# Softmax weight folded into each inner product, diagonals by relu pick by pick instead of by head

## The diff under test

The softmax weight becomes the scalar operand of the inner product, which had the constant 1.0 there; `inner` then holds weight x inner product, one column for each of the tile's 64 picks, for two tiles. As the weight is positive, relu can come after it: ACT makes each diagonal with Relu in place of Copy. `vals`, its instruction and `f_val` are gone. ACT waits for each pick on `f_in`. ACT and PE take the picks of head h at position h, not h-1, and `exps` goes ahead of the diagonals of head 6.

```diff
@@ scalar: tile @@
-                    for h in range(1, HEADS + 1):
+                    for h in range(HEADS):
...
-                        act.wait_ge(f_val, t * HEADS + h)
-                        for k in range(TOPK):
-                            j = (h - 1) * TOPK + k
+                        if look and h == 6:
+                            exps(t + 1)
+                        for j in range(h * TOPK, (h + 1) * TOPK):
+                            act.wait_ge(f_in, t * PICKS + j + 1)
                             if not static(t) or t * PICKS + j >= DSLOTS:
                                 act.wait_ge(f_pe, t * PICKS + j - DSLOTS + 1)
-                            act.activation(dg[:, j % DSLOTS, 0:R], ident[0:R, 0:R], ACT.Copy,
-                                           scale=vals[:, (h - 1) % 2, k:k + 1]).then_inc(f_dg, 1)
-                        if look and h == 6:
-                            exps(t + 1)
+                            act.activation(dg[:, j % DSLOTS, 0:R], ident[0:R, 0:R], ACT.Relu,
+                                           scale=inner[:, s, j:j + 1]).then_inc(f_dg, 1)
@@ vector: tile @@
+                    if not static(t) or t >= 2:
+                        dve.wait_ge(f_dg, (t - 1) * PICKS)
...
-                            dve.scalar_tensor_tensor(junk[:, j % 2, :], ring[j % RING][:, 0:D], 1.0, xc[:, s, :],
-                                                     ALU.mult, ALU.mult, accum_out=inner[:, h % 2, k:k + 1])\
-                               .then_inc(f_in, 1)
-                        dve.wait_ge(f_in, t * PICKS + (h + 1) * TOPK)
...
-                        dve.scalar_tensor_tensor(vals[:, h % 2, :], inner[:, h % 2, :], 0.0, prob[:, s, h, :],
-                                                 ALU.max, ALU.mult).then_inc(f_val, 1)
+                            dve.scalar_tensor_tensor(junk[:, j % 2, :], ring[j % RING][:, 0:D], prob[:, s, h, k:k + 1],
+                                                     xc[:, s, :], ALU.mult, ALU.mult,
+                                                     accum_out=inner[:, s, j:j + 1]).then_inc(f_in, 1)
@@ tensor: tile @@
-                    for h in range(1, HEADS + 1):
+                    for h in range(HEADS):
...
-                        if look and h <= 4:
+                        if look and 1 <= h <= 4:
...
-                        for k in range(TOPK):
-                            j = (h - 1) * TOPK + k
+                        for j in range(h * TOPK, (h + 1) * TOPK):
```

More of the change, by code:

```diff
@@ L626, in gnn_peer_kernel @@
         f_m, f_top, f_fin, f_e, f_idx = (sem(n) for n in ("f_m", "f_top", "f_fin", "f_e", "f_idx"))
-        f_in, f_val, f_dg, f_pe, f_o = (sem(n) for n in ("f_in", "f_val", "f_dg", "f_pe", "f_o"))
+        f_in, f_dg, f_pe, f_o = (sem(n) for n in ("f_in", "f_dg", "f_pe", "f_o"))
         f_m2, f_rc, f_prob, f_xc, f_xr = (sem(n) for n in ("f_m2", "f_rc", "f_prob", "f_xc", "f_xr"))
@@ L675, in gnn_peer_kernel @@
         idx = small(2 * PICKS, i32).rearrange("p (s j) -> p s j", s=2)
-        inner = small(2 * TOPK).rearrange("p (s k) -> p s k", s=2)
-        vals = small(2 * TOPK).rearrange("p (s k) -> p s k", s=2)
+        inner = small(2 * PICKS).rearrange("p (s j) -> p s j", s=2)
         comb = small(D)
@@ L1008, in tile @@
                             need(dve, f_in, t * PICKS + j - 1)
-                            dve.scalar_tensor_tensor(junk[:, j % 2, :], ring[j % RING][:, 0:D], 1.0, xc[:, s, :],
-                                                     ALU.mult, ALU.mult, accum_out=inner[:, h % 2, k:k + 1])\
-                               .then_inc(f_in, 1)
-                        dve.wait_ge(f_in, t * PICKS + (h + 1) * TOPK)
-                        if not static(t) or t * HEADS + h >= 2:
-                            dve.wait_ge(f_dg, (t * HEADS + h - 1) * TOPK)
-                        dve.scalar_tensor_tensor(vals[:, h % 2, :], inner[:, h % 2, :], 0.0, prob[:, s, h, :],
-                                                 ALU.max, ALU.mult).then_inc(f_val, 1)
+                            dve.scalar_tensor_tensor(junk[:, j % 2, :], ring[j % RING][:, 0:D], prob[:, s, h, k:k + 1],
+                                                     xc[:, s, :], ALU.mult, ALU.mult,
+                                                     accum_out=inner[:, s, j:j + 1]).then_inc(f_in, 1)
                         if look and 1 <= h <= 4:
```

## What the kernel has to compute

```python
scores, best = lax.top_k(all_scores, TOP_K)
indices = jnp.take_along_axis(all_idx, best, axis=-1)
w_d = w_down[indices]
w_u = w_up[indices]
inner = jnp.einsum('bd,bhkd->bhk', x, w_d)
vals = jax.nn.relu(inner) * jax.nn.softmax(scores, axis=-1)
out = jnp.einsum('bhk,bhkd->bd', vals, w_u)
```

## The kernel as it stood

| | us |
|---|---|
| median of 3 runs (2054.61 to 2060.59) | 2054.99 |
| the profiled execution, its own time | 2055.98 |
| its span, first to last instruction | 2054.2 |
| busy: PE / DVE / ACT / POOL | 1786.1 / 1472.6 / 1078.8 / 1373.2 |
| mean granted TensorE clock | 0.946 |

### Profiler output for the unedited kernel

The page is one execution under the profiler, slowest core; times in us unless marked ns, Lnnn a source line. Parts: engine busy times, 40 slices in busy tenths (PEclk is TensorE's granted clock), DMA queues, the critical chain, the costliest instruction groups (busy, mean ns, idle before and its releaser), DMA issues.

```text
span 2054.2 us, 26744 instructions
## 1 busy us (share of the span) xinstructions
PE 1786.1 (87%) x5262; PEld 837.6 (41%) x5262; DVE 1472.6 (72%) x3926; ACT 1078.8 (53%) x1779; POOL 1373.2 (67%) x1186
## 2 busy tenths in 40 slices
PE   7759999999999999995869897979797979798877
PEld 3324444444444444442434343535353535353432
DVE  6856888888887888884366776767676777676854
ACT  1167998998999999895113232323232323232221
POOL 2075888888888888883055777767676767676774
PEclk9979999999999999998889999999898999899998
DMA  9785888888888888885067999999999999998997
GB/s 347 267 295 129 166 171 168 168 170 168 170 168 170 172 166 171 168 168 81 31 251 274 357 347 358 347 342 364 344 344 338 329 348 345 344 346 328 390 389 276
DMA packets 177597, 527.71 MB, mean 257 GB/s; under 512 B 22142, under 2 KB 33278, under 8 KB 176096
## 3 DMA queue, kind: packets, MB, share of 16 engines
q0 software_dynamic: 145600, 475.08, 76.2%
q1 hardware_dynamic: 29488, 47.25, 6.6%
q10 hardware_dynamic: 2416, 4.46, 0.6%
HBM read 465.94 MB, written 60.76 MB: 256 GB/s over the span
## 4 chain that ended last, share of the span: by engine, by line
PE 30%; DVE 10%; issue 6%; DMA 4%; ACT 1%; POOL 1%; DVEq 0%; POOLq 0%; ACTq 0%; SPq 0%
PE bank L1144 16%; PE bank L1040 4%; PE bank L1087 4%; PE bank L1099 4%; DMA wide<-in_w_du,w 4%; DVE wide L1009 2%; DVE wide L912 1%; POOL wide L747 1%; DVE w L963 1%; DVE wide L970 1%; DVE wide L968 1%; DVE w L971 1%; PE bank L1034 1%; DVE w L958 1%; DMA wide<-agg_d 1%
## 5 line engine op out<-in xcount | busy, mean ns | idle before, releaser
L747 POOL DMA_INDIRECT wide<-in_w_du,w x620 | 670.3, 1081 | 375.2 <-PE bank L1144 149.9
L1144 PE MATMUL bank<-wide 128*128 128x512 f32 x1240 | 578.4, 625 | 94.4 <-ACT wide L869 94.4
L604 PE MATMUL bank<-w,wide 128*128 128x512 f32 x1360 | 621.2, 600 | 0.0
L1009 DVE SCALAR_TENSOR_TENSOR wide<-wide 128x512 f32<-128x512 f32 x620 | 405.6, 694 | 168.1 <-DMA wide<-in_w_du,w 158.4
L1144 PEld LDWEIGHTS bank<-wide 128*128 128x128 f32 x1240 | 245.0, 200 | 415.8 <-issue 276.0
L604 PEld LDWEIGHTS bank<-w,wide 128*128 128x128 f32 x1360 | 245.3, 190 | 308.1 <-issue 307.9
L464 POOL DMA_INDIRECT agg_d<-wide x170 | 289.6, 1704 | 68.0 <-issue 26.5
L869 ACT ACTIVATE wide<-ident,w 128x128 f32<-128x128 f32 x640 | 212.8, 393 | 210.8 <-DVE w L1016 117.3
L450 POOL DMA_INDIRECT wide<-P_d,wide x170 | 204.9, 1205 | 135.8 <-DVE wide L536 84.9
L561 DVE SCALAR_TENSOR_TENSOR wide<-wide 128x1024 f32<-128x1024 f32 (+1 forms) x174 | 209.1, 1201 | 63.0 <-ACT wide L494 62.8
L491 ACT ACTIVATE wide<-wide 128x1024 f32<-128x1024 f32 (+1 forms) x174 | 179.3, 1031 | 95.6 <-DVE wide L522 89.1
(11 more groups left out here) (114 smaller groups left out, 1606.7 us busy)
## 6 DMA issues: line engine op xcount, KB each, us to landing
wide<-in_dst_row SPq DMA_DIRECT2D x10, 1088.0 KB, 10.6
wide<-in_w_du,w POOLq DMA_INDIRECT x620, 6.2
agg_d<-wide POOLq DMA_DIRECT2D x22, 256.0 KB, 18.2
wide<-in_ea_t SPq DMA_DIRECT2D x85, 64.0 KB, 3.3
wide<-in_x SPq DMA_DIRECT2D x20, 256.0 KB, 6.7
wide<-agg_d SPq DMA_DIRECT2D x20, 256.0 KB, 4.2
w1a<-in_W SPq DMA_DIRECT2D x4, 1024.0 KB, 11.5
wide<-P_d,wide POOLq DMA_INDIRECT x170, 4.4
```

Of the source, the lines that this page charges most:

```text
L604: last = pe.matmul(Wb[t % 2][0:R, :], hT[:, t % 2, k, 0:R], w2[:, k, :], start=(k == 0), stop=(k == KC - 1))
L747: pool.indirect_dma_start(out=ring[k], out_offset=None, in_=w_du, in_offset=bass.IndirectOffsetOnAxis(ap=idx[:, s, j:j + 1], axis=0), boun ...
L1009: dve.scalar_tensor_tensor(junk[:, j % 2, :], ring[j % RING][:, 0:D], 1.0, xc[:, s, :], ALU.mult, ALU.mult, accum_out=inner[:, h % 2, k:k ...
L1144: pe.matmul(banks[s][0:R, :], dg[:, j % DSLOTS, 0:R], ring[j % RING][:, D:2 * D], start=(j == 0), stop=(j == PICKS - 1)).then_inc(f_pe, 1)
```

## Expected

Ring slots freed too late were taken to bound the kernel. Seven periods x 6.7 = 47, plus 1, 8.3, 1.3 and 7.5, give 65.1; 2055.98 - 65.1 - 1.0 = 1990 us, forecast 1980 to 1998, 8-in-10 range 1972 to 2018.

## Timing with the edit

New time over old: 0.973, so faster.

| | before | after |
|---|---|---|
| median (4 runs each), us | 2057.79 | 2003.14 |
| lowest to highest | 2054.61 to 2060.79 | 2002.06 to 2004.74 |
| span of the profiled execution | 2054.2 | 2002.4 |
| N6 to N6, mean of seven | 101.1 | 95.9 |

The ratio is 0.973, with an interval of 0.971 to 0.976. So 54.7 us are gained, where the prediction had 65. 2003 lies in its range of 1972 to 2018, but not in its narrower forecast of 1980 to 1998. The profile after has all the steps that the prediction named, and one that it lacks.

What follows compares the result with a forecast made beforehand.

Steps and rivals of the forecast that it cites:

- What bounds it: Ring slots come back from PE too late, so POOL's gathers wait 149.9 us, chiefly around tile boundaries.
- The PE part: PE between w3 and w4: same number of picks and same batches, 37.9 us as before, cost 0.
- The DVE part: DVE's path through D5 and D6: dropped instruction -0.6, scalar from memory +0.9, together +0.3, rounded to +0.4 us.
- The boundary: From N6's end to w3's end: w3 ends 7.2 us earlier; 6.7 us gained per period with DVE's cost and rounding.
- Where the stall goes: Within a period: DVE's F and N6 are late next, and PE idles some 6.5 us ahead of P6.
- start of tile 8: Tile 7 to 8: POOL's first gather directly follows PE's start on pick 48, so tile 8 starts 8.3 us earlier.
- the gathers of tiles 8 and 9: The wait at tile 9, with the slow picks after it, goes: 1.3 us gained.
- Low clock in the fed stretches: PE fed pick by pick stays at 1.2 GHz, 1.71 us a pick: 80 us slower, some 2135; chance 6%.
- The gathers give back part: POOL and transfers slow each other at boundaries, losing 3 us each and 3 at tile 8: 2014; chance 17%.
- No change: The wait for the slot becomes an equal one on DVE: 2050 to 2060 us; chance 4%.
- More is gained: Clock stays up through P6, the pointer costs nothing, gathers of tiles 8 and 9 run at 1.31: 1975; chance 16%.
- What would show it: Signs: 8 to 12 us wait at first picks only, N6 to N6 94 to 95, last product to addition 2 to 3.

Runs made afterwards that it cites:

- e3: The changed kernel with constant 1.0 as the inner product's scalar, leaving the softmax weight out of the result; 1999.1 us, ratio 0.972.
- e10: The changed kernel with finish (F) on DVE and exps on ACT moved from ahead of pick 48 to between picks 50 and 51; 1995.7 us.
- e6: The changed kernel with seven filler matmuls on PE ahead of head 6's picks in the looked-up tiles; 2003.5 us, ratio 0.974.
- e12: The changed kernel with tiles 2 and 3 written out, the hardware loop covering only tiles 4 to 7; 1991.3 us, ratio 0.968.

## Review

### Why the prediction was right, and which terms were off

**What bounds it** was right. The ring came free too late, because the picks of head 6 waited for N6. Now they don't; PE's wait is 6.74 us ahead of P6, and P6, P7 and P0 follow each other.

**The PE part**, 37.9 unchanged: it was 37.6 to 37.9, and 39.5 once, 1.1 over the seven periods. **The DVE part**, +0.4: measured over the seven periods +2.8, so 0.40 each. Its terms, -0.6 and +0.9, add up to 0.3, and the 0.4 was a rounding up. The pointer's 0.05 to 0.06 is 0.057, and e3's trace shows it on the path.

**The boundary** is the term that was mis-sized. The step was "w3 ends at 1784.3 and not at 1791.5: 7.2 us less", and its 28.5 us for what remains of the 35.7. At the five boundaries without a jump it is 28.7 on average, so the steps in it (P7 behind N6, P0, B1 at full clock) were right. I carried it to all seven, "so this one stands for them". At the two where the loop jumps back, 33.9 and 31.8 are measured: 8.7 us together of the 10.7 that the seven periods lack. DVE's stall there lay beside the wait for the gathers before (4.46 and 4.26 us, where the gathers alone gave 1.3 to 3.3); the change took that wait away and left the stall, which is 5.17 and 4.64 now. The part "Where the stall goes" looked for what is late next among DVE's F and N6, and not at the loop. Another 1.0 is the rest of the boundaries, which e10 puts down to the gathers' pace, and 1.1 the PE part. That 2003 still lies in the range is partly luck: its upper end was set for slower gathers, and the jump, which no rival named, used that room.

**The other terms** against the traces, forecast and measured: tile 0, 1 and -0.5 (the edge part ended 1.6 us later in this execution, which is chance); start of tile 8, 8.3 and 8.9; the gathers of tiles 8 and 9, 1.3 and -0.6; the end, 7.5 and 7.8. With 36.3 for the periods that is 51.9; the span fell by 51.8.

**The rivals.** *Low clock in the fed stretches* did not come: 0.98 in tile 9. The Trainium skill (TensorE: Matmul & The Clock Gate, "A second HAM failure mode: psum-queue depth-cycling") has frequent short idleness make the clock swing; by that rule the change would lose. The trace disagrees: PE idled 0.15 to 0.3 us before most picks, one every 1.3 us, and kept the clock, where eight picks at once and a pause had 0.90. It fell once in these 79 us, to 0.83 over 1960 to 1970, at the longest wait, 2.12 us ahead of 1964.61. *The gathers give back part*, 3 us per boundary: they gave back 0.9, and 1.9 in tiles 8 and 9. *No change* did not come, and there was no new table load (three in either trace). *More is gained*: of its parts, the clock in P6 was worth nothing (e6).

**What would show it.** The wait at the first pick of a tile was forecast at 8 to 12 and is 4.4 to 11.5; small ones stay at j = 56 (2.5 and 2.9 in tiles 4 and 6). N6 to N6 is 95.9, not 94 to 95. The last product and the last addition are 1.7 us apart, not 2 to 3.

### What to carry to other kernels

A boundary read in one tile stands for the others only if the program is the same there: look at the ones where a hardware loop jumps back by themselves, since a stall that lies beside a wait can stay unseen until the wait goes. A finer wait and an earlier place belong together: the place without the finer wait made this kernel 36 us slower, the wait without the place gave some 7 of 55. Before moving a step later to unblock one engine, list the transfers that its end releases; here the load behind N6 cost more than the move gave.

### What the hardware showed

- Behind a jump back of the hardware loop DVE's next instruction came 5.7 to 6.2 us after the branch, which itself took 0.07, and DVE stood idle for 5.17 and 4.64 us of that, marked "issue"; in the kernel before it came after 4.5 and 4.3 us. PE's sequencer went on within 0.3 us at the same jumps. Entering the loop cost DVE nothing (e12). The Trainium skill (Advanced Engine Details and Errata, "Control Flow Timing") puts a compare-and-branch at about 108 ns; by that the two jumps would cost 0.2 us, an estimate. The branch's own row agrees with that order of size, the time behind it does not. In DVE's gaps the queue "instruction" moved four packets and three, where it moves 70 in the 962 us from 1040 on, one in 14 us. That fits instructions of the body's start being fetched again; that DVE waited for just these packets is my reading, and no run moved them.
- In the looped tiles w4 to N6 takes 1.9 us more than in written-out ones. F is a chain of small instructions. In e12's looped tile 4 DVE's sequencer has 12 instructions of register arithmetic during F, in the written-out tile 3 none. No run changed this arithmetic alone, so that it is the whole cause is not shown.
- A scalar operand read from memory costs a product of 512 elements 0.057 us (694 to 751 ns).
